# First two head pairs' halves swapped on TensorE; last batch's gates, scatters and shared-expert items rescheduled; tail sums split in an attention and mixture-of-experts layer

**Profiler page.** One profiled execution on the slowest core, in us unless ns is written; L12 is line 12 of the kernel. 1 busy time (PEld: TensorE's weight loads), 2 busy tenths in 40 slices (PEclk: granted clock), 3 DMA queues, 4 the chain that ended last, 5 costly groups with the idle time before them and its releaser, 6 DMA issues. The chain is left out here.

```text
span 734.8 us, 13032 instructions
## 1 busy us (share of the span) xinstructions
PE 637.7 (87%) x3981; PEld 398.2 (54%) x3981; DVE 498.5 (68%) x1239; ACT 385.9 (53%) x944; POOL 495.8 (67%) x470
## 2 busy tenths in 40 slices
PE   3679999999999999999999999999989998888500
PEld 2345565555555555555655555555455686667400
DVE  6837787777787997787889777798675343333217
ACT  2536665566755656675566657565441354444303
POOL 4599677656765555798887788772726277777752
PEclk9979999999999999999999999999999999999955
DMA  6336644564444645512111121110361243333243
GB/s 225 101 122 230 204 145 151 187 216 165 144 155 159 217 163 168 191 44 64 42 42 42 49 67 42 42 42 5 116 293 50 77 132 111 111 115 108 72 171 143
DMA packets 58565, 90.41 MB, mean 123 GB/s; under 512 B 9985, under 2 KB 27521, under 8 KB 57345
## 3 DMA queue, kind: packets, MB, share of 16 engines
q1 hardware_dynamic: 32592, 39.76, 19.0%
q10 hardware_dynamic: 20784, 38.80, 14.6%
q0 software_dynamic: 5120, 11.02, 4.1%
HBM read 22.96 MB, written 49.81 MB: 99 GB/s over the span
## 5 line engine op out<-in xcount | busy, mean ns | idle before, releaser
L745 ACT ACTIVATE arena<-psum,neg_max 128x512 f32<-128x512 f32 x256 | 173.7, 684 | 183.4 <-DVE neg_max L948 183.4
L948 DVE TENSOR_REDUCE neg_max<-psum 128x1 f32<-128x512 f32 x256 | 164.8, 685 | 94.3 <-PE psum L395 93.4
L409 PE MATMUL psum<-ident,arena 128*128 128x128 f32 x1024 | 140.6, 281 | 2.0 <-ACT probsT L764 2.0
L424 PE MATMUL psum<-probsT,arena 128*64 128x512 f32 x512 | 138.0, 618 | 0.0
L409 PEld LDWEIGHTS psum<-ident,arena 128*128 128x128 f32 x1024 | 110.3, 141 | 50.8 <-issue 40.0
L1402 POOL DMA_INDIRECT choices<-headT,y_idx x96 | 91.9, 958 | 42.0 <-issue 28.4
L1316 POOL TENSOR_TENSOR qk_flat<-qk_flat,rope_sb 128x512 f32<-128x512 f32 x31 | 39.6, 1279 | 79.9 <-DMA qk_swap<-qk_flat 79.9
L956 DVE COPY probsT<-psum 128x512 f32<-128x512 f32 x128 | 87.0, 680 | 3.0 <-PE psum L409 2.9
L1333 POOL TENSOR_TENSOR qk_lo<-qk_flat,qk_hi 128x512 fp32r<-128x512 f32 x63 | 80.8, 1283 | 4.9
L764 ACT ACTIVATE probsT<-psum 128x512 f32<-128x512 f32 x128 | 76.1, 595 | 4.8 <-PE psum L409 4.8
L395 PE MATMUL psum<-qk_hi,qk_lo 64*128 64x512 f32 x256 | 64.2, 497 | 14.1 <-POOL qk_lo L1333 7.9
(11 more groups left out here) (147 smaller groups left out, 1028.4 us busy)
## 6 DMA issues: line engine op xcount, KB each, us to landing
rows<-shared_sb ACTq DMA_DIRECT2D x36, 1024.0 KB, 6.8
qk_swap<-q_sin SPq DMA_DIRECT2D x128, 64.0 KB
qk_swap<-qk_flat SPq DMA_DIRECT2D x124, 64.0 KB
probsT<-rows SPq DMA_DIRECT2D x96, 72.0 KB, 1.9
arena<-in_expert_w SPq DMA_DIRECT2D x4, 1536.0 KB, 12.4
arena<-choices SPq DMA_DIRECT2D x4, 1024.0 KB, 7.9
choices<-headT,y_idx POOLq DMA_INDIRECT x96
wqk_raw<-in_wqk SPq DMA_DIRECT2D x8, 128.0 KB, 4.2
```

The source lines that it names most:

```text
L409: mm = nc.tensor.transpose(psum[:, (TURN_A, TURN_B)[a], i * P:(i + 1) * P], probs[:, 2 * (p % 2) + a, i, j * P:(j + 1) * P], ident[:])
L424: mm = nc.tensor.matmul(psum[HALF_ROWS[a], MIX, :], v_sb[:, j, pair // TILES, col:col + HEAD_DIM], probsT[:, n % 2, a, :], start=(j == 0), ...
L745: nc.scalar.activation(probs[:, 2 * (s % 2) + a, j, :], psum[:, u % SCORE_BANKS, :], ACT.Exp, bias=neg_max[:, s % 2, a, j:j + 1], accum_ou ...
L948: nc.vector.tensor_reduce(neg_max[:, s % 2, a, j:j + 1], psum[:, u % SCORE_BANKS, :], AX_X, ALU.max, negate=True).then_inc(maxed, 1)
```

**Old kernel.**

| | before |
|---|---|
| time, median of 3 runs | 737.65 us (736.37 to 740.65) |
| profiled execution: its time, its span | 736.62 us, 734.8 us |
| busy share of PE, DVE, ACT, POOL | 87%, 68%, 53%, 67% |
| 10 to 25 us (ahead of the first scores): PE, DVE, POOL busy | 10.31, 12.51, 7.11 us of 15 |
| 100 to 500 us (attention): PE, DVE, POOL busy | 390.23, 322.34, 289.32 us of 400 |
| 550 to 580 us (shared items, last scatters): PE, DVE, POOL busy | 28.30, 15.75, 15.55 us of 30 |
| 600 to 706 us (expert loop): PE, DVE, POOL busy | 78.27, 32.96, 80.44 us of 106 |
| 706 to 735 us (tail): PE, DVE, POOL busy | 0.00, 16.95, 6.95 us of 29 |

**Task.**

```python
def rotate(t):
    t1, t2 = (t[..., :half], t[..., half:])
    return jnp.concatenate([t1 * cos - t2 * sin, t2 * cos + t1 * sin], axis=-1)
...
xn = (x - mu) / jnp.sqrt(var + 1e-05) * ln_gamma + ln_beta
q, k, v = jnp.split(xn @ w_qkv, 3, axis=-1)          # 16 heads of 64
qr, kr = (rotate(q), rotate(k))
scores = jnp.einsum('bhid,bhjd->bhij', qr, kr) * HD ** (-0.5)
out = jnp.einsum('bhij,bhjd->bhid', softmax(scores), v)
attn = out.transpose(0, 2, 1, 3).reshape(b, n, INNER) @ w_out + b_out
...
logits = flat @ router_w.T + router_bias             # 32 experts
topk_scores, topk_idx = jax.lax.top_k(softmax(logits), 4)
topk_scores = topk_scores / topk_scores.sum(axis=-1, keepdims=True)
h = silu(einsum('nd,ehd->neh', flat, gate_w)) * einsum('nd,ehd->neh', flat, up_w)
sel = jnp.take_along_axis(einsum('neh,edh->ned', h, down_w), topk_idx[:, :, None], axis=1)
out = (sel * topk_scores[:, :, None]).sum(axis=1)
out = out + silu(flat @ sgate_w.T) * (flat @ sup_w.T) @ sdown_w.T
...
x = layernorm(x + attn(x));  x = layernorm(x + ffn(x))   # x is (4, 512, 128), f32
```

**Modification.** Rotary swap: for the first two pairs, q and k are multiplied by the sine table into `q_sin`, and a product on TensorE with a permuted identity (`swap_ident`) swaps the halves in PSUM; VectorE adds the result, ScalarE takes the high part, VectorE the low part. The swap DMAs and GpSimd's part for these two pairs are gone; the later pairs are as before. The first three v projections and the third pair's projections stand at other steps of slot 0, `norm_apply(0, b)` moves into later slots, and the addition of the output bias to `x_tok` is done batch by batch in slots 0, 5, 6 and 7.

Last batch: the rank products stand one shared item earlier and the expert table's steps one to two; the gates are worked out tile by tile straight into `x_rows`, and each tile's scatters follow its own gates. Shared items 12 to 15 (the last batch's) stand in the expert loop, at pairs 6, 10, 14 and 18; for their PSUM banks, `E_TURN`, `E_HIDDEN` and `E_DOWN` have one bank instead of two.

Tail: for batches 1 to 3, GpSimd adds `x_tok` to its own sum, and VectorE adds that to its pair sum.

```diff
--- before.py
+++ after.py
...
@@ -254,9 +259,15 @@
 
             return m // PAIRS, m % PAIRS // TILES, m % TILES
 
-        def v_tasks(s):
-
-            return {-2: (0, 1), -1: (2,)}.get(s, (s + 3,) if lives(s) and lives(s + 3) else ())
+        def v_tasks(s, j):
+
+            if s == 0:
+                return ((0,), (1,), (), (2, 3))[j]
+            return (s + 3,) if j == 0 and lives(s) and lives(s + 3) else ()
+
+        def qk_step(s):
+
+            return 2 if s == 0 else 1
 
         def turn_bank(norm, b):
             if norm == 0 and b == 0:
...
@@ -286,8 +297,21 @@
             return rank_slot(0) + 4 + b * -(-TILES * TOP_K // SCATTERS)
 
         SHARED_GATE, SHARED_UP, SHARED_Y = (0, 1), (2, 3), (4, 5)
-        E_TURN, E_GATE_UP, E_HIDDEN, E_DOWN = (0, 1), (2, 3), (6, 7), (4, 5)
+        LATE_GATE, LATE_UP, LATE_Y = 1, 5, 7
+        E_TURN, E_HIDDEN, E_DOWN, E_GATE_UP = 0, 6, 4, (2, 3)
+
+        def late_item(q):
+
+            n, rest = divmod(q - LATE_FIRST, LATE_STEP)
+            return EARLY_ITEMS + n if rest == 0 and 0 <= n < SHARED else None
         LAST_B = BATCH - 1
+
+        FIRST_SWAP = (MIX, TURN_B)
+        FIRST_PAIRS = 2
+
+        def v_bank(m):
+
+            return {0: TURN_A, 2: TURN_A, 3: MIX}.get(m, MISC_1)
...
-                swap(0, s + 2)
-                if s > -2:
+                if s >= 0:
+                    swap(0, s + 2)
                     swap(1, s + 2)
...
@@ -431,15 +455,29 @@
                 if m == 0:
                     pe.wait_ge(wqk_staged, min(p, PAIRS - 1) + 1)
                     if pair == 0:
-                        pe.wait_ge(xT_lo_done, b + 1)
+                        pe.wait_ge(xT_hi_done, b + 1)
                     positive(pe, y_added, 2 * (p - 5) + 2)
                     positive(pe, q_flat_done, p)
                 else:
-                    positive(pe, v_kept, min(p + 2, SLOTS) if p > 0 else 0)
+                    positive(pe, k_flat_done, p)
+                    positive(pe, v_kept, (0, 0, 2)[p] if p < 3 else min(p + 2, SLOTS))
                     wait_routed(p - 2)
                 dst = psum[:, (MISC_0, MISC_1)[m], :]
-                three(dst, wqk_hi[:, pair, m, :], wqk_lo[:, pair, m, :], xT_hi[:, b, :], xT_lo[:, b, :])\
+                w_hi, w_lo = wqk_hi[:, pair, m, :], wqk_lo[:, pair, m, :]
+                nc.tensor.matmul(dst, w_lo, xT_hi[:, b, :], start=True, stop=False)
+                nc.tensor.matmul(dst, w_hi, xT_hi[:, b, :], start=False, stop=False)
+                if m == 0 and pair == 0:
+                    pe.wait_ge(xT_lo_done, b + 1)
+                nc.tensor.matmul(dst, w_hi, xT_lo[:, b, :], start=False, stop=True)\
                     .then_inc((q_projected, k_projected)[m], 1)
+
+            def swap_first(p, m):
+
+                pe.wait_ge(first_sin, 2 * p + m + 1)
+                pe.wait_ge(ident_step, 4)
+                positive(pe, turned_by[m], p)
+                nc.tensor.matmul(psum[:, FIRST_SWAP[m], :], swap_ident, q_sin[:, (p + m) % 2, :], start=True, stop=True)\
+                    .then_inc(first_swapped, 1)
 
...
@@ -542,9 +583,8 @@
             turn_normed(0, 0)
             project_qk(0, 0)
             project_qk(0, 1)
-            project_v(-2, 0)
-            project_v(-2, 1)
-            project_v(-1, 2)
+            swap_first(0, 0)
+            swap_first(0, 1)
             project_qk(1, 0)
             project_qk(1, 1)
 
...
-                    if j == 0 and lives(s):
-                        for m in v_tasks(s):
-                            project_v(s, m)
-                    if j == 1 and lives(s) and lives(s + 2):
+                    if s == 0 and j == 0:
+                        swap_first(1, 0)
+                        swap_first(1, 1)
+                    for m in v_tasks(s, j):
+                        project_v(s, m)
+                    if j == qk_step(s) and lives(s) and lives(s + 2):
                         project_qk(s + 2, 0)
                         project_qk(s + 2, 1)
                     if 4 * s + j - 5 >= 0 and lives((4 * s + j - 5) // 4):
...
             shared_up(1)
-            for k in range(2, SHARED_ITEMS + 2):
-                if k < SHARED_ITEMS:
+            for k in range(2, EARLY_ITEMS + 2):
+                if k < EARLY_ITEMS:
                     shared_up(k)
                 if k == 2:
                     pe.wait_ge(y_added, 2 * SLOTS)
@@ -610,22 +652,22 @@
                 shared_down(k - 2)
                 if k == 2:
                     route_logits(LAST_B, MISC_1)
-                if k == 5:
+                if k == 4:
                     pe.wait_ge(r_biased, BATCH)
                     route_ranks(LAST_B, MISC_1)
+                if k == 6:
+                    table_turn()
                 if k == 7:
-                    table_turn()
-                if k == 8:
                     table_sum()
-                if k == 10:
+                if k == 9:
                     table_spread()
...
                 pe.wait_ge(x_tile_in[q % AHEAD], 32 * (q // AHEAD + 1))
-                positive(pe, e_taken, q - 1)
+                positive(pe, e_taken, q)
...
                 pe.wait_ge(e_hidden, q + 1)
-                positive(pe, e_hiddenT, q - 1)
+                positive(pe, e_hiddenT, q)
...
                 pe.wait_ge(e_hiddenT, q + 1)
-                positive(pe, e_scaled, q - 1)
+                positive(pe, e_scaled, q)
...
             pe.wait_ge(t_ready, 1)
-            pe.wait_ge(s_silu, SHARED_ITEMS)
-            pe.wait_ge(s_hidden, SHARED_ITEMS)
-            pe.wait_ge(s_added, BATCH)
+            pe.wait_ge(s_silu, EARLY_ITEMS)
+            pe.wait_ge(s_hidden, EARLY_ITEMS)
+            pe.wait_ge(s_added, BATCH - 1)
+
+            def late_up(k):
+
+                positive(pe, s_hidden, k)
+                n = k % SHARED
+                nc.tensor.matmul(psum[:, LATE_GATE, :], shared_sb[:, n, 0, :], xT[:, LAST_B, :], start=True, stop=True)\
+                    .then_inc(s_gated, 1)
+                nc.tensor.matmul(psum[:, LATE_UP, :], shared_sb[:, n, 1, :], xT[:, LAST_B, :], start=True, stop=True)\
+                    .then_inc(s_upped, 1)
+
+            def late_down(k):
+
+                pe.wait_ge(s_hidden, k + 1)
+                n = k % SHARED
+                for i in range(TILES):
+                    mm = nc.tensor.matmul(psum[:, LATE_Y, i * P:(i + 1) * P], hidden_s[:, k % 2, i * P:(i + 1) * P],
+                                          shared_sb[:, n, 2, :], start=(n == 0 and i == 0), stop=(n == SHARED - 1),
+                                          skip_group_check=True)
+                mm.then_inc(s_downed, 1)
+
             for n in range(4):
                 pe.wait_ge(experts_in[n], 16)
             expert_of = {}
...
+                if late_item(q) is not None:
+                    late_up(late_item(q))
+                if late_item(q - 2) is not None:
+                    late_down(late_item(q - 2))
 
 
         @block.scalar
...
                 act.dma_start(x_tok[:, tiles_of(b), :], x_dram[:, b, :, :]).then_inc(x_in[b], 16)
+            def first_high(p, m):
+
+                act.wait_ge(turned_by[m], p + 1)
+                nc.scalar.activation(qk_hi[:, p % 2, m, :], qk_flat[:, p % 2, m, :], ACT.Copy).then_inc(qk_hi_done[m], 1)
+
             norm_std(0, 0)
             norm_std(0, 1)
             high_part(0)
             norm_std(0, 2)
+            first_high(0, 0)
             norm_std(0, 3)
-            keep_v(0)
-            act.wait_ge(k_flat_done, 1)
-            for piece in range(4):
-                src, dst = HALF * piece, HALF * (piece ^ 1)
-                act.dma_start(qk_swap[dst:dst + HALF, 0, 1, :], q_sin[src:src + HALF, 1, :]).then_inc(swapped[1][0], 16)
-            keep_v(1)
-            keep_v(2)
-            keep_k(1)
+            first_high(0, 1)
 
             for s in range(LAST):
                 for j in range(TILES):
...
@@ -887,11 +962,12 @@
                 nc.vector.tensor_tensor(first, first, chosen_y[:, b, :, 1, :], ALU.add).then_inc(pair_sum, 1)
                 dve.wait_ge(pair_sum, b + 1)
                 x_b = x_tok[:, tiles_of(b), :]
-                nc.vector.tensor_tensor(x_b, x_b, first, ALU.add).then_inc(summed, 1)
-                dve.wait_ge(summed, 2 * b + 1)
+                if b == 0:
+                    nc.vector.tensor_tensor(first, first, x_b, ALU.add).then_inc(summed, 1)
+                    dve.wait_ge(summed, 1)
                 dve.wait_ge(all_sum, b + 1)
-                nc.vector.tensor_tensor(x_b, x_b, chosen_y[:, b, :, 2, :], ALU.add).then_inc(summed, 1)
-                dve.wait_ge(summed, 2 * b + 2)
+                nc.vector.tensor_tensor(x_b, first, chosen_y[:, b, :, 2, :], ALU.add).then_inc(summed, 1)
+                dve.wait_ge(summed, b + 2)
...
-            def finish_first_q():
-
-                flat = qk_flat[:, 0, 0, :]
-                dve.wait_ge(swapped[0][0], 64)
```

(193 more changed lines are left out.)

42 lines of the change are left out of this document (23 added, 19 removed).

**Effect.** The edit saved 0.77% of the run time.

| | before | after |
|---|---|---|
| time, median of 20 runs | 737.75 us (736.01 to 741.68) | 731.74 us (729.14 to 738.15) |
| profiled execution: its time, its span | 736.62, 734.8 us | 729.50, 727.6 us |

The ratio is 0.9923 (95% interval 0.9904 to 0.9942). The profiled execution of the changed kernel is the second fastest of its 20, so its trace shows a span 7.2 us shorter than before, 1.2 us more than the medians show.

What follows compares the result with a forecast made beforehand. Head waits on GpSimd's low part, then PE bounds attention, GpSimd's indirect DMAs the expert loop and GpSimd's second addition the tail. Gains 9 + 5.5 + 2 = 16.5 us, from 737.65 to 721 us, range 713 to 729.

Steps and rivals of the forecast that it cites:

- 9 (head): Kernel start into attention: without the DMA round trip, first scores near 19 us, second slot near 33; 9 us gained.
- 5.5 (middle): Last batch's scatters and the expert loop's opening: earlier ranks, gates by tile and four shared items gone gain 5.5 us.
- 2 (tail): Last sums: VectorE loses an addition in three batches, GpSimd's second addition (1.26 us) sets the pace; net 2 us gained.
- the forecast's second slot: In attention: the second slot starts near 33 us instead of 42.05, after about 13 us of VectorE work in slot 0.
- its three terms: In the middle: ranks one item earlier about 2.2 us, gates by tile about 1.7, four shared items gone about 1.5.
- The third term: At the expert loop's opening: with four shared items gone, PE no longer holds it back; about 1.5 us gained.
- The rival of the forecast: Expert loop: single banks chain engines, 3.0 us a pair instead of 2.52, 744 us; slower by over 0.5% given 0.04.

**Why the prediction was wrong.**

It forecast a gain of 16.5 us, as 9 (head) + 5.5 (middle) + 2 (tail); measured were 6.0 us in the medians (737.75 to 731.74, ratio 0.9923) and 7.2 in the spans of the two profiled executions. The direction was right; the head was sized too large, the middle left out two costs, and the tail had the wrong sign.

**The main cause of the gain is the head.** With the change at the head and in attention alone, and the rest as before, the kernel took 732.26 us, ratio 0.9924, as much as the whole change within its interval (0.9897 to 0.9950). The first scores started at 19.75 us instead of 25.23 ("near 19 us" was forecast). The product with the sine table was already 1.72 us earlier (11.89 instead of 13.61 us), as the projections start sooner; from it to the first scores it took 7.86 us instead of 11.62, with a swap through PE, VectorE and ScalarE in place of a round trip through DMA and GpSimd. No run separates the two parts.

**The head, 9 us forecast, 6.8 measured at slot 1, 7.6 at slot 2 and 6.1 at the last.** Slots are counted from 0, so the forecast's second slot is slot 1. The step that failed is "the second slot starts near 33 us, and from there attention is bound by PE and only shifts". Slot 1 started at 35.26 us, as slot 0 took 15.5 us: PE waited there 2.7 us for ScalarE to evict the third v projection, which stood in one step with the fourth. That was not the whole bound: with the two spread over two steps slot 1 started at 34.48 us, but PE then waited 3.66 us ahead of slot 2 and the time did not move (732.43 us, ratio 0.9925). The third pair of heads still goes through swap transfers and GpSimd, and its low part ended at 49.66 us in the changed kernel, 0.5 us ahead of slot 2. Its transfers were queued behind two of 1 MB that clear the expert regions, with the DMA engines over 90% busy for 6 us. With the v projections spread and those clears moved to later slots, slot 2 led by 8.40 us and the kernel took 729.05 us (ratio 0.9891); even then PE waited 1.08 us for the third pair. So taking two pairs off the slow path left the third pair on it as the next bound, and the changed order of the start put all of that pair's transfers (from 31.7 us) behind the clears (29.6 us), where before its first ones had been ahead of them (32.6 and 33.4 us).

Here the Trainium skill, page "DMA: Bandwidth & Descriptors", section "Issuing engines are not separate DMA queues", says that DMAs started from different engines run on the same 16 DMA engines and interleave. The trace agrees: swaps issued by SyncE took 4.23 us for four beside clears issued by ScalarE, and 2.50 us without them.

The waits had a second price that the forecast did not count. After the 2.67 us for ScalarE the changed kernel ran at a granted clock of 0.50 from 36 to 38 us, and the first step of slot 1 took 4.17 us; in the kernel with the head's change alone the clock stayed at 1.00 after the same wait, and the step took 2.62. With the v projections spread, PE came back from its 3.66 us at 0.50 as well, and the first step of slot 2 took 5.20 us instead of 3.64. The kernel before paid too: after its 7.48 us of idle the clock was 0.50 to 46 us.

**Lost inside attention, 1.5 us, put at nothing in the sum.** The lead fell by 0.84 us in slot 3, 0.35 in slot 5 and 0.38 in slot 27. In slot 3 the normalisation that had stood ahead of attention (0.17 and 1.62 us on VectorE) now runs ahead of the row maxima: PE's second step of that slot starts after 4.20 us instead of 3.63. At that point of the slot VectorE has no room. In the two traces where none of its four scalings was slowed (0.34 us each, where the first took 0.85 in the changed kernel), the same slot lost only 0.33 and 0.34 us. In slot 27 PE waited 1.11 us for VectorE instead of 0.74. This is read from the timelines and was not isolated by a run.

**The middle, 5.5 us forecast, 2.1 measured.** The step that failed is that the sum priced the opening of the expert loop by PE's release alone, and put two costs there at nothing; its three terms held as far as they were measured. With the ranks one item earlier and the gates by tile the last batch's first scatter had 3.8 us more lead than the last slot (9.89 against 6.07; 3.9 forecast). The third term was 1.5 us because PE no longer holds the opening of the expert loop back: from the first load of a tile to its turn on PE it took 4.63 us before and 2.99 after, 1.6 us less. But PE had then been idle for 7.27 us, and came back at a granted clock of 0.50 (1.2 GHz); its first gate and up product took 2.07 us instead of 1.13. And the single bank for the turned tiles puts a ScalarE eviction between the first two turns (0.56 us of wait). The forecast weighed the single banks in the loop, not in its opening. From the first turn to the first scatter to choices it took 6.04 us before, 6.98 with the single banks and PE kept busy at full clock by eight products of no use, and 9.34 in the changed kernel: 0.9 us for the banks and 2.4 for the clock. So the opening lost 1.7 us in place of winning 1.5: the distance from the last scatter to rows to the first to choices grew from 13.96 to 15.64 us.

Moving the four shared items was worth its place all the same. With all 16 ahead of the expert loop and the single banks kept, the first turn came 7.18 us behind the first load, and the first scatter to choices 3.35 us later than in the whole change. Against a kernel with the items ahead and two banks the worth is about 1 us. That is an estimate: 3.35 us less the 2.4 us by which its opening (8.44 us, its first gate and up product at half clock too) exceeded the 6.04 of two banks at full clock.

**The tail, 2 us forecast, 0.7 lost.** The forecast counted the additions taken from VectorE and then GpSimd's second addition at 1.26 us as the pace. It priced that addition as if VectorE stood still. Beside VectorE's work GpSimd's took 1.6 to 1.8 us, VectorE's last addition took 1.64 and 1.66 us instead of 0.69 in two of the three batches, and in the second batch VectorE waited 1.22 us for GpSimd. With the old sums put back, the tail went from 22.19 to 21.57 us (21.45 before). The Trainium skill, "SBUF — State Buffer", section "SBUF: two separate sides", says that a VectorE operation with two SBUF inputs and a GpSimd operation that reads SBUF take a shared pair of ports in turn, as a lock. By that rule the trace agrees: 1.64 us is the 0.69 of the addition alone and about 1 us of waiting.

**What held.** The rival of the forecast, that single banks chain the engines and stretch the expert loop to 3.0 us a pair (744 us), did not come: 119.92 us against 119.95, with GpSimd's scatters back to back in both.

**What stays open.** The changed kernel's runs spread over 9 us (729.1 to 738.2), and its median lies 2.2 us above the profiled execution. The traces offer one candidate: in slots 14 to 16 kernels with the same code there lost between 0 and 4.1 us of their lead, and the three that lost most (2.6, 2.6 and 4.1 us) were those in which a product of VectorE ahead of the row maxima took 1.8 us beside a GpSimd addition that had started just ahead of it, instead of the 0.69 us of those that lost under 0.8 us, where the addition started 0.6 us later. The whole change's own trace, with 1.66 us and no loss, does not fit that simple rule. Whether this is what spreads the runs was not tested. It also blurs the run with the clears moved: its trace lost 2.6 us there, and its span (727.5 us) is no shorter than the changed kernel's (727.6), though its median is.

**What to carry to other kernels.**

When a slow path is shortened for the first items, look for the first item that still takes it, and for the transfers that it now meets: here the third pair's swap became the bound 30 us into the kernel. Work moved off PE in front of a wait gains only up to the next releaser (1.6 us at the loop's opening), and the idle time that it leaves can cost more than that in clock (2.4 us there): count both. Two distances that come out the same in two kernels (13.96 and 13.98 us here) need not have the same bound; split them at the event in between. Work moved from VectorE to GpSimd beside VectorE's own SBUF work has to be priced with both running, and a lower busy share over a whole stage doesn't show that there is room ahead of the operation that PE waits for.

**What the runs showed of the hardware.**

When two float32 additions of 128x512 with both inputs in SBUF met, one on VectorE and one on GpSimd, the one that started second took 1.6 to 1.8 us, whichever it was; the other took about its usual time, 0.69 us on VectorE and 1.26 us on GpSimd (in the kernel before, GpSimd's of 718.37 us took 1.26 us and VectorE's of 718.45 us 1.73). In one case, with 0.04 us between the starts, it was the first that took longer. Even a VectorE operation of 128x4 elements took 0.94 us instead of 0.16 in the changed tail beside GpSimd. The same wait of PE did not always bring its clock down: after 2.67 us for ScalarE the granted clock was 0.50 from 36 to 38 us in the changed kernel and 1.00 in the one with the head's change alone. A float32 product of 128x512 with the permuted identity took about 1.6 us where the other products of the stretch took 0.63 us each, and 1.13 us where they took 0.40, so a swap on PE costs less than the four issues alone of a swap by DMA (2.4 to 4.2 us). In the first 15 us the clock column shows 1.00 in both traces although the products took 0.63 us, not 0.40, and in the kernel before this lasts to 26 us: there the durations tell the clock, not the column.
